# Adding the softplus's rounding remainder on TensorE instead of GpSimd, in a fused Mamba and convolution kernel

**Profiler page.** One profiled execution on the slowest core, in us unless ns is written; L12 is line 12 of the kernel. 1 busy time (PEld: TensorE's weight loads), 2 busy tenths in 40 slices (PEclk: granted clock), 3 DMA queues, 4 the chain that ended last, 5 costly groups with the idle time before them and its releaser, 6 DMA issues.

```text
span 1021.0 us, 12518 instructions
## 1 busy us (share of the span) xinstructions
PE 834.4 (82%) x4230; PEld 360.4 (35%) x4230; DVE 849.0 (83%) x553; ACT 679.7 (67%) x1157; POOL 787.6 (77%) x370
## 2 busy tenths in 40 slices
PE   6676869796979796979797978787979777579798
PEld 3323323232343442323443423232525222264343
DVE  2499999999989989999989899989899999734251
ACT  1677878787858778788778687868585874231220
POOL 0378989999999898999998989998989899500000
PEclk9887979797989798979898988888989977779999
DMA  6616152635261526362525254534343431000001
GB/s 165 232 57 212 65 206 75 207 98 209 85 210 55 209 73 209 93 209 73 209 73 205 77 173 129 177 105 168 114 167 111 138 127 42 1 0 1 1 31 51
DMA packets 41449, 123.51 MB, mean 121 GB/s; under 512 B 7501, under 2 KB 9641, under 8 KB 41385
## 3 DMA queue, kind: packets, MB, share of 16 engines
q1 hardware_dynamic: 39200, 122.39, 35.3%
q10 hardware_dynamic: 2184, 0.33, 0.2%
HBM read 119.55 MB, written 3.15 MB: 120 GB/s over the span
## 4 chain that ended last, share of the span: by engine, by line
PE 39%; DVE 23%; issue 15%; ACT 13%; POOL 9%; ACTq 0%; DMA 0%; DVEq 0%; POOLq 0%
DVE bank L770 10%; PE bank L1104 10%; DVE state L770 8%; PE bank L983 7%; PE bank L1048 6%; PE bank L962 5%; ACT bank L563 5%; PE bank L976 5%; ACT product L587 5%; POOL state L483 4%; POOL state L492 4%; PE bank L1011 3%; DVE dt L796 1%; PE bank L1039 1%; DVE state L780 1%
## 5 line engine op out<-in xcount | busy, mean ns | idle before, releaser
L483 POOL TENSOR_TENSOR state<-u,b_wide 128x1024 f32<-128x1024 f32 x176 | 414.7, 2365 | 21.2 <-PE bank L983 21.2
L983 PE MATMUL bank<-state,ident 64*64 64x512 f32 x2048 | 305.7, 685 | 12.0 <-POOL state L492 12.0
L492 POOL TENSOR_TENSOR state<-state,c_wide 128x1024 f32<-128x1024 f32 x128 | 302.3, 2362 | 16.7 <-DVE state L770 16.6
L770 DVE TENSOR_TENSOR_SCAN bank<-bank,state 128x1024 f32<-128x1024 f32 x128 | 292.1, 2282 | 8.9 <-ACT bank L563 8.9
L563 ACT ACTIVATE bank<-dt,a_neg 128x512 f32<-128x512 f32 x352 | 227.1, 678 | 56.3 <-DVE state L770 29.9
L976 PE MATMUL bank<-ident,product 128*128 128x128 f32 x640 | 104.2, 316 | 126.2 <-ACT product L587 84.5
L770 DVE TENSOR_TENSOR_SCAN state<-state,bank 128x1024 f32<-128x1024 f32 x80 | 182.3, 2278 | 3.9 <-PE bank L976 3.2
L780 DVE TENSOR_TENSOR state<-bank,c_wide 128x1024 f32<-128x1024 f32 x128 | 156.8, 1225 | 13.3
L976 PEld LDWEIGHTS bank<-ident,product 128*128 128x128 f32 x640 | 85.5, 163 | 188.4 <-ACT product L587 98.6
L587 ACT ACTIVATE product<-u_tok,b_tok 128x256 f32<-128x256 f32 x320 | 134.0, 494 | 3.9 <-PE bank L976 3.7
L962 PE MATMUL bank<-x_t,w_tap 128*128 128x512 f32 x256 | 133.8, 640 | 1.5 <-DVE x_t L385 0.9
(11 more groups left out here) (96 smaller groups left out, 665.3 us busy)
## 6 DMA issues: line engine op xcount, KB each, us to landing
c_wide<-bc_rows SPq DMA_DIRECT2D x128, 512.0 KB, 6.9
b_wide<-bc_rows SPq DMA_DIRECT2D x80, 512.0 KB, 5.3
b_wide<-bc_rows SPq DMA_DIRECT2D x16, 256.0 KB, 5.3
x_t<-in_x_dram SPq DMA_DIRECT2D x4, 512.0 KB, 4.9
out_dram<-x_t SPq DMA_DIRECT2D x8, 256.0 KB, 2.0
k_room<-in_L_conv_w_dram SPq DMA_DIRECT2D x2, 576.0 KB, 7.1
bc_rows<-dbc SPq DMA_DIRECT2D x16, 64.0 KB, 1.6
state<-in_L_conv_W_in_dram SPq DMA_DIRECT2D x2, 256.0 KB
```

Source lines behind the costliest of these rows:

```text
L483: pool.tensor_tensor(tile(n), u[:, :, :], over_halves(b_wide[:, PLAIN.index(s), :]), ALU.mult).then_inc(plain_input, 1)
L492: pool.tensor_tensor(tile(n), tile(n), over_halves(c_wide[:, n % NST, :]), ALU.mult).then_inc(output_pool, 1)
L770: dve.tensor_tensor_scan(flat(target), flat(decay), flat(source), 0.0, ALU.mult, ALU.add).then_inc(scanned, 1)
L983: return pe.matmul(y_sum[64 * h:64 * h + 64, b, :], weights[rows, :], source[rows, h, :], start=first, stop=last)
```

**Starting point.**

- time, median of 3 runs: 1022.75 us (1022.35 to 1027.38)
- profiled execution: 1022.82 us, span 1021.0 us
- VectorE busy: 849.0 us (83%)
- TensorE busy: 834.4 us (82%)
- GpSimd busy: 787.6 us (77%)
- ScalarE busy: 679.7 us (67%)
- mean granted TensorE clock: 0.896 of full speed
- GpSimd subtraction, L503: 16 times, 2349 ns each
- VectorE lost part, L791: 16 times, 1200 ns each
- VectorE addition to dt, L796: 16 times, 1215 ns each

**Computes.**

```python
dt = softplus(einsum('blr,er->ble', dbc[..., :DT_RANK], W_dt) + b_dt)
...
def step(h, inp):
    dt_t, B_t, C_t, x_t = inp
    dA = exp(dt_t[:, :, None] * A)                       # 16 states
    h = dA * h + (dt_t * x_t)[:, :, None] * B_t[:, None, :]
    return h, einsum('bdn,bn->bd', h, C_t)
```

**Change tried.** Before: VectorE writes w - 1 - e, GpSimd forms relu(v) minus that, and VectorE adds log(1 + e). After: ScalarE writes -w, VectorE forms -w + 1 + e, the negated lost part, TensorE adds it onto the logarithm in PSUM with two identity matmuls (step 9), and VectorE adds the two PSUM banks to relu(v) in place. The semaphore of GpSimd's result gives way to one of TensorE's.

```diff
+AT_REST = 9
-        rest_ready = sem("rest_ready")
+        rest_mm = sem("rest_mm")
 # GpSimd
-                if s == AT_LOST:
-                    wait(pool, lost_ready, k + 1)
-                    wait(pool, relu_ready, 2 * k + 2)
-                    pool.tensor_tensor(sp_l[:, :, :], dt[m][:, :, :], sp_l[:, :, :],
-                                       ALU.subtract).then_inc(rest_ready, 1)
 # ScalarE
-                    act.activation(works, sp_e[:, :, :], ACT.Identity, bias=1.0).then_inc(one_ready, 1)
+                    act.activation(works, sp_e[:, :, :], ACT.Identity, bias=-1.0, scale=-1.0).then_inc(one_ready, 1)
 # VectorE
                     dve.scalar_tensor_tensor(sp_l[:, :, :], works, 1.0, sp_e[:, :, :],
-                                             ALU.subtract, ALU.subtract).then_inc(lost_ready, 1)
+                                             ALU.add, ALU.add).then_inc(lost_ready, 1)
                 if s == AT_ADD:
-                    wait(dve, ln_ready, k + 1)
-                    wait(dve, rest_ready, k + 1)
-                    dve.tensor_tensor(dt[m][:, :, :], works, sp_l[:, :, :], ALU.add).then_inc(dt_ready, 1)
+                    wait(dve, rest_mm, 2 * k + 2)
+                    wait(dve, relu_ready, 2 * k + 2)
+                    dve.tensor_tensor(dt[m][:, :, :], works, dt[m][:, :, :], ALU.add).then_inc(dt_ready, 1)
 # TensorE, between the transposes of a state's input and the sum of an earlier state
+                if s == AT_REST:
+                    wait(pe, ln_ready, k + 1)
+                    for h in range(HALVES):
+                        pe.matmul(work[h], ident[:, :], sp_l[:, h, :], start=False, stop=True,
+                                  skip_group_check=True).then_inc(rest_mm, 1)
```

**Effect.** The kernel now needs 0.87% more time.

The changed kernel takes 1032.03 us, the median of seven runs (1029.81 to 1033.74), against 1022.75 us (seven runs, 1020.68 to 1027.38); the ratio is 1.0087, with a 95% interval of 1.0067 to 1.0107. It is slower, by about 9 us, just under one per cent. The profiled execution has a span of 1030.6 us against 1021.0.

A forecast was written before the change was run, and what follows sets the result against it. The prediction took VectorE to bound the loop. Delays of 3 us in nine chunks and 7 us in six, less 4 us given back, made +6 us: 1028.5 us forecast, range 1017 to 1040.

The forecast's parts named there:

- slower as the likeliest case: Whole kernel: slower by over 0.5%, chance 0.45; within 0.5% had 0.33, faster by over 0.5% had 0.22.
- The main mechanism: TensorE, in order: waits for the logarithm, does two products, then sums state 6 and turns state 11, late for VectorE's scan.
- 3 + 7 - 4: Whole loop: 3 us in nine chunks, 7 us in six with output projection, 4 us given back; +6 us.
- VectorE bounds the loop and GpSimd's freed time is off the path: Loop: VectorE has some 50 us work per chunk and little idle time; GpSimd's freed 2.35 us per chunk buy little.
- u comes earlier: GpSimd: without its subtraction, the product of dt and the input is made sooner, which may shorten waits behind it.
- The products at half clock, 3.5 us: TensorE behind the logarithm: both products start at half clock after the idle gap and last about 3.5 us.
- The transposes of state 11 late by 0.3 to 0.4 us in nine chunks, 3 us: Chunks without output projection: TensorE's turn ends 0.3 to 0.4 us after VectorE's scan would start, about 3 us altogether.
- The six chunks with output projection, 1.2 us each at the addition of the output, 7 us: TensorE works there without a gap up to VectorE's output addition, so the delay is about 1.2 us each, 7 us.
- Earlier u and a warmer TensorE may give back some 4 us: Whole loop: u made sooner and TensorE less slowed by idling may take some 4 us off the added time.
- The strongest case for the other side: Products find TensorE at full clock and keep it, nothing is late, earlier u shortens waits: 1017 us; faster's chance 0.22.

**Why the prediction was right in direction and range, and which terms were off.**

The forecast was 1028.5 us (1017 to 1040), with slower as the likeliest case at a chance of 0.45; it came to 1032.03 us. The main mechanism was right, and the cost of the products was set too low. That the sum (3 + 7 - 4, which on 1022.75 gives 1028.75) missed by little more than 3 us is partly luck, as its terms erred in both directions.

- **The main cause.** The two float32 products that add the remainder start after 5.03 us in which TensorE idles for the logarithm, and so run at half its clock: granted 0.50, 3.78 us instead of 1.98. With the sum behind them they delay the transposes of state 11, the next state whose input TensorE transposes, and VectorE, which is full, waited for those in all fifteen chunks of the loop, 9.8 us in sum. With the idle gap filled with useless products the clock stayed at 1.00 and the same change took 1017.44 us, 0.9925 of the kernel before (0.9896 to 0.9955), where the plain change has 1.0087. That the products' length carries it was shown a second way: with bfloat16 products, at half clock as well but only 1.03 us long, it took 1018.87 us. With the wait for the logarithm alone and no products it took 1017.39 us, so the wait is not the cause.
- **VectorE bounds the loop and GpSimd's freed time is off the path: right in the main.** With the remainder left out altogether, so that GpSimd is relieved and TensorE gets nothing, the kernel took 1018.81 us against 1023.22 beside it: 4.4 us (4.2 to 9.2 by the interval of the ratio), for 37.6 us of GpSimd work.
- **"u comes earlier": wrong for the most part.** GpSimd multiplies the input of state 15 before it makes u, the product of dt and the input for the next chunk, and that waits for a sum on TensorE that now stands behind the new products. In the chunk that was looked at, u started 6.2 us after the addition to dt before (451.92 to 458.13) and 5.8 us after it in the changed kernel (458.15 to 463.93). GpSimd's freed time turned into waits: 35.7 us more for TensorE's sums, 25.5 more for scans.
- **The products at half clock, 3.5 us: right in kind, short in size.** They took 3.57 to 3.78 us, and the sum behind them 1.1 to 1.8 us where 1.1 was reckoned; in the chunk that was looked at it took 1.64 us, at a granted clock of 0.63.
- **The transposes of state 11 late by 0.3 to 0.4 us in nine chunks, 3 us: under-sized.** In the nine chunks without output projection the scan waited 0.20 to 1.00 us, 5.9 us in all.
- **The six chunks with output projection, 1.2 us each at the addition of the output, 7 us: a little over, and in the wrong place.** Most of the delay came out at the scan of state 11 (3.95 us over six), and the output additions waited only 1.5 us more in sum (11.7 to 13.2), 5.5 us together.
- **The start was left out of the sum.** There the first addition to dt waits for the products with no other work to hide them: 4.3 us, against 1.9 us for GpSimd before. That is 2.4 us more, once.
- **"Earlier u and a warmer TensorE may give back some 4 us": near in size.** GpSimd's relief alone gave the 4.4 us above, 1.4 of them at the first addition (1.9 to 0.5 us of waiting). From that kernel to the changed one, 1018.81 to 1032.03 us, the products and their wait cost 13 us, where 3 + 7 = 10 were reckoned: the cost is the term that was short. What a warmer TensorE gave back is not separated from the rest.

The strongest case for the other side was the right one to name: a TensorE at full clock through the gap, 1017 us. The plain change did not bring it about; with the gap filled it came, at 1017.44 us. That the 1017 us were met so closely is luck, as no sum stood behind them.

The Trainium skill's "TensorE: Matmul & The Clock Gate", in Part 1 on the clock gate, describes two states, 1.2 and 2.4 GHz, with activity releasing the lower one. The trace agrees: after the gap of 5.03 us the window of the products has 0.50 of full speed, and with the gap filled with useless products 1.00.

**What to carry to other kernels.**

Price a product that is put behind a long wait on TensorE at the clock it will find there, by the rows that already stand behind such a gap, and not at its usual length: here it was 3.78 us against 1.98. Work moved off a full-looking engine pays only if that engine's end is waited for; VectorE had waited 1.9 us for the subtraction in the whole loop, and removing it, with nothing put on TensorE, was worth 4.4 us. Where the gap can't be closed, make the product shorter (in bfloat16, 1.03 us for both, where the data allow it) or keep TensorE busy up to it.

**What was unexpected in the hardware's behaviour.**

Useless work made the kernel faster: 67 us of products with zero weights, placed in idle time, took the change from 1032.03 to 1017.44 us and the mean granted clock of the profiled execution from 0.921 to 0.956. And a plain 5 us wait in the same place, which leaves TensorE at 0.50 of its clock for the next sum, cost nothing that can be measured (1017.39 us with it, 1018.81 without): in this kernel half clock mattered only where the work behind the gap was long enough to keep the full engine waiting.
